# First layer of a four-layer perceiver: from two lanes of tiles to one program of streams, with GpSimd dividing and the values stationary

**Profiler page.** One profiled execution on the slowest core, in us unless ns is written; L12 is line 12 of the kernel. 1 busy time (PEld: TensorE's weight loads), 2 busy tenths in 40 slices (PEclk: granted clock), 3 DMA queues, 4 the chain that ended last, 5 costly groups with the idle time before them and its releaser, 6 DMA issues. The chain is left out here.

```text
span 2335.2 us, 25212 instructions
## 1 busy us (share of the span) xinstructions
PE 1739.6 (74%) x9334; PEld 1280.8 (55%) x9334; DVE 872.2 (37%) x2915; ACT 628.1 (27%) x1433; POOL 189.7 (8%) x192
## 2 busy tenths in 40 slices
PE   4988888896299748823799989839997367753994
PEld 3775657575277525512466656627886245542773
DVE  5244454434310145686355532310011444451111
ACT  1322324232022014424344433302221122221210
POOL 0000000000300122300122000020000100002002
PEclk9789999877599869955788869959999565555997
DMA  4010000102534130000000000034543200013342
GB/s 197 1 44 1 24 21 1 44 1 81 211 129 149 58 74 27 1 0 24 13 19 28 1 1 1 1 144 166 172 169 127 66 19 19 1 39 111 110 136 82
DMA packets 58780, 146.63 MB, mean 63 GB/s; under 512 B 16069, under 2 KB 40674, under 8 KB 50082
## 3 DMA queue, kind: packets, MB, share of 16 engines
q1 hardware_dynamic: 54050, 132.43, 16.6%
q0 software_dynamic: 4608, 12.59, 1.7%
HBM read 124.09 MB, written 20.89 MB: 62 GB/s over the span
## 5 line engine op out<-in xcount | busy, mean ns | idle before, releaser
L344 PE MATMUL PS<-work 128*128 128x256 f32 (+6 forms) x2880 | 607.6, 373 | 18.1 <-PEq L269 10.9
L344 PEld LDWEIGHTS PS<-work 128*128 128x128 f32 (+2 forms) x2880 | 485.6, 190 | 139.7 <-issue 37.1
L344 PE MATMUL PS<-params,work 128*128 128x256 f32 (+1 forms) x928 | 223.0, 393 | 21.8 <-DVE X L1434 19.6
L1179 ACT ACTIVATE work<-PS,work 128x256 f32<-128x256 f32 (+2 forms) x248 | 121.8, 491 | 378.0 <-PE PS L344 378.0
L344 PEld LDWEIGHTS PS<-params,work 128*128 128x128 f32 x928 | 171.5, 212 | 63.0 <-issue 34.5
L344 PE MATMUL PS<-work,params 128*128 128x128 f32 (+4 forms) x416 | 134.9, 490 | 22.5 <-DMA work<-ctxT 16.7
L950 POOL DMA_INDIRECT slots_in<-XN_all,work x48 | 50.4, 1049 | 1134.8 <-DVE work L1071 1121.1
L344 PE MATMUL PS<-params,XNT_all 128*128 128x512 f32 x256 | 124.0, 641 | 24.9 <-DVE work L691 24.3
L1197 DVE TENSOR_TENSOR work<-PS,work 128x256 f32<-128x256 f32 (+2 forms) x78 | 33.0, 423 | 256.3 <-PE PS L344 256.3
L1187 DVE COPY work<-PS 128x256 f32<-128x256 f32 (+2 forms) x56 | 22.3, 440 | 256.1 <-PE PS L917 256.1
L344 PEld LDWEIGHTS PS<-work,params 128*128 128x128 f32 (+2 forms) x416 | 77.5, 229 | 53.9 <-issue 29.7
(11 more groups left out here) (348 smaller groups left out, 2368.8 us busy)
## 6 DMA issues: line engine op xcount, KB each, us to landing
work<-l2f_experts SPq DMA_DIRECT2D x28, 1024.0 KB, 5.3
work<-l0f_experts SPq DMA_DIRECT2D x14, 1024.0 KB, 5.3
work<-l3f_experts SPq DMA_DIRECT2D x14, 1024.0 KB, 5.2
slots_out<-work SPq DMA_DIRECT2D x68, 128.0 KB
work<-ctxT SPq DMA_DIRECT2D x16, 512.0 KB
work<-slots_in SPq DMA_DIRECT2D x62, 128.0 KB, 2.1
params<-params_a SPq DMA_DIRECT2D x1, 5696.0 KB, 21.9
params<-params_e SPq DMA_DIRECT2D x1, 4354.0 KB, 30.2
```

The costliest lines, as they stand in the source:

```text
L344: last = nc.tensor.matmul(out_, lhsT(i), rhs(i), start=(first and i == 0), stop=(last_ and i == n - 1))
L1179: nc.scalar.activation(HT[n % 2][:, j, :], PS[:, k % 4 * 512:k % 4 * 512 + size], ACT.Gelu, bias=B1[n % 2][:, j:j + 1]).then_inc(S("gelu"), 1)
```

**Starting point.**

| what | value |
| --- | --- |
| median of 3 runs | 2310.37 us (2307.36 to 2322.16) |
| span of the profiled execution | 2335.2 us |
| TensorE busy over the span | 1739.6 us (74%) |
| VectorE, ScalarE, GpSimd busy | 872.2, 628.1, 189.7 us |
| layer 0's first two parts in the trace | from 0 to about 572 us |

**Reference program.**

```python
xn = layer_norm(_layernorm(x), ln_g, ln_b)          # the "twice" of the kernel
cn = layer_norm(context, cln_g, cln_b)
q = heads(xn @ Wq) * 64 ** -0.5                     # 16 heads of 64
k, v = jnp.split(cn @ Wkv, 2, axis=-1)              # one k and one v for all heads
attn = jax.nn.softmax(jnp.einsum('bhid,bjd->bhij', q, k) + mask[:, None], axis=-1)
out = join(jnp.einsum('bhij,bjd->bhid', attn, v)) @ Wout
val, gate = jnp.split(xn @ W1, 2, axis=-1)
x = x + out + jax.nn.silu(gate) * val @ W2

xn = _layernorm(x)
q, k, v = jnp.split(xn @ w_qkv.T, 3, axis=-1)
att = jax.nn.softmax(q @ k.T / 16, axis=-1)
y = jnp.einsum('bqk,bvd->bqd', att, v) @ w_fc.T + b_fc   # sums of att times sums of v
x = x + layer_norm(xn + y, gamma, beta)
```

**Patch.** The first block, its barrier and the two lanes go. One program takes their place:

- x is loaded and normed in two halves of 4 tiles; parameters come in seven pieces, in the order of their use.
- Queries are made for 4 tiles at a time (512 moving columns). The hidden layer is computed transposed, so it needs no transposes.
- The context's norm, transposes, keys and values of all tiles run between the chunks of the hidden layer, ahead of all attention.
- Attention has 32 units of 1,024 scores a token. Mask and scores are added, then a maximum with negation: four VectorE instructions for the two halves. VectorE takes the reciprocals of the sums, and GpSimd multiplies the probabilities by them, in place, before the transposes. In the mix the values are stationary (64 columns) and 128 columns of probabilities move, so the mix comes out transposed. Scores are issued three units ahead, over four buffers.
- The score's and the mix's matmuls alternate between the two halves of the array's rows, and of its columns.
- In self attention the query and key weights are folded into one matrix, and value and output weights into another; three sets of tiles (4, 2, 2) pass through it, the first set beside the attention units.

```diff
+    ("l0a_bfc", P, (D,)), ("l0a_gamma", P, (D,)), ("l0a_beta", P, (D,)),
 ]
...
+    def bank(n):
+        return PS[:, 512 * n:512 * n + 512]
...
+    class Banks:
+        def __init__(self, pe, count):
+            self.pe, self.reader = pe, [None] * count
+        def wait(self, n):
+            if self.reader[n]:
+                self.pe.wait_ge(*self.reader[n])
+        def until(self, n, sem, count):
+            self.reader[n] = sem, count
...
+    SM0 = [work(4, KEYS) for _ in range(4)]
+    PT0 = [CTXT0[0].rearrange("p a b -> p (a b)"), CTXT0[1].rearrange("p a b -> p (a b)")]
...
+    def a_sync(sp):
+        sp.dma_start(X[:, 0:4, :], dram["x"][:, 0:4, :]).then_inc(S("x 0"), 16)
+        for n in (0,):
+            sp.dma_start(PARAM[:, CUTS_OF_A[n]:CUTS_OF_A[n + 1]], dram["params_a"][:, CUTS_OF_A[n]:CUTS_OF_A[n + 1]])\
+                .then_inc(A_LOADED[n], 16)
+        sp.dma_start(CONST[:], dram["consts"]).then_inc(S("consts"), 16)
+        sp.dma_start(X[:, 4:8, :], dram["x"][:, 4:8, :]).then_inc(S("x 1"), 16)
+        for n in (1, 2):
+            sp.dma_start(PARAM[:, CUTS_OF_A[n]:CUTS_OF_A[n + 1]], dram["params_a"][:, CUTS_OF_A[n]:CUTS_OF_A[n + 1]])\
+                .then_inc(A_LOADED[n], 16)
...
+    def a_vector(dve):
+        c = Chain(dve, S("vector"))
+        nc.vector.memset(W1Q[:], 0.0).then_inc(S("zeros"), 1)
+        def first_norm(g):
+            dve.wait_ge(S(f"x {g}"), 16)
+            for t in HALVES[g].tiles:
+                c.go(nc.vector.bn_stats(AllTiles.bn[:, t, :], X[:, t, :]))
+            tiles_rstd(c, HALVES[g], twice=True)
+            if g == 0:
+                dve.wait_ge(A_LOADED[0], 16)
+            for t in HALVES[g].tiles:
+                c.go(nc.vector.scalar_tensor_tensor(XNA[:, t, :], X[:, t, :], AllTiles.mean_var[:, t, 0:1], A["l0x_ln_g"],
+                                                    ALU.subtract, ALU.mult))
+            c.settle()
+            for t in HALVES[g].tiles:
+                nc.vector.scalar_tensor_tensor(XNA[:, t, :], XNA[:, t, :], AllTiles.rstd[:, t:t + 1], A["l0x_ln_b"],
+                                               ALU.mult, ALU.add).then_inc(S("x normed"), 1)
...
+        def gate(n):
+            g, chunk = n // HB, n % HB
+            hidden = HIDDEN_T[g][:, chunk, :]
+            dve.wait_ge(S("tanh"), n + 1)
+            c.do(nc.vector.scalar_tensor_tensor(hidden, TANH0[n % 2], 1.0, bank(2 * (n % 2) + 1), ALU.add, ALU.mult))
+            nc.vector.scalar_tensor_tensor(hidden, hidden, 0.5, bank(2 * (n % 2)), ALU.mult, ALU.mult)\
+                .then_inc(S("gated"), 1)
...
+        def least(u):
+            t, k = u // 4, u % 4
+            if k == 0:
+                dve.wait_ge(S(f"mask {t % 2}"), 16 * (t // 2 + 1))
+            dve.wait_ge(S("scores"), u + 1)
+            if u >= 4:
+                dve.wait_ge(S("turned"), 2 * (u - 3))
+            for r in range(2):
+                part = SM0[u % 4][:, 2 * r:2 * r + 2, :]
+                nc.vector.tensor_tensor(part, bank(r).rearrange("p (b k) -> p b k", k=KEYS),
+                                        MASK0[t % 2].rearrange("p (b k) -> p b k", k=KEYS), ALU.add).then_inc(S("masked"), 1)
+                dve.wait_ge(S("masked"), 2 * u + r + 1)
+                nc.vector.tensor_reduce(LEAST0[u % 4][:, 2 * r:2 * r + 2], part, AX, ALU.max, negate=True)\
+                    .then_inc(S("least"), 1)
+        def reciprocal(u):
+            dve.wait_ge(S("exp"), 4 * (u + 1))
+            nc.vector.reciprocal(RECS0[u % 4][:], SUMS0[u % 4][:]).then_inc(S("recs"), 1)
+        def keep_mix(u):
+            dve.wait_ge(S("mixed"), u + 1)
+            nc.vector.tensor_copy(OT0[u % 2].rearrange("p (r b q) -> p b r q", r=2, b=2),
+                                  bank(4)[:, 0:D].rearrange("p (b r q) -> p b r q", r=2, b=2)).then_inc(S("mix kept"), 1)
...
+        def self_attention(s):
+            group = SETS[s]
+            n, cols = group.count, group.cols
+            tiles_rstd(c, group)
+            for t in group.tiles:
+                nc.vector.tensor_scalar(XN_ALL[:, t, :], X[:, t, :], AllTiles.mean_var[:, t, 0:1], AllTiles.rstd[:, t:t + 1],
+                                        ALU.subtract, ALU.mult).then_inc(S("l0a normed"), 1)
+            yield
+            dve.wait_ge(S("l0a xnT"), DC * (s + 1))
...
+        aside = [self_attention(s) for s in range(len(SETS))]
+        for w in range(3, A_UNITS + 6):
+            if w < A_UNITS:
+                least(w)
+            if w <= A_UNITS:
+                reciprocal(w - 1)
+            if 0 <= w - 4 < A_UNITS:
+                keep_mix(w - 4)
+            if w >= 9 and (w - 6) % 4 == 3:
+                residual((w - 6) // 4)
+            for s in STEPS_ASIDE.get(w, ()):
+                next(aside[s])
+        in_turn(aside[2], aside[1])
...
+        def exps(u):
+            for n in range(4):
+                act.wait_ge(S("least"), 2 * u + n // 2 + 1)
+                nc.scalar.activation(SM0[u % 4][:, n, :], SM0[u % 4][:, n, :], ACT.Exp, bias=LEAST0[u % 4][:, n:n + 1],
+                                     accum_out=SUMS0[u % 4][:, n:n + 1]).then_inc(S("exp"), 1)
+        def keep_turned(u):
+            for r in range(2):
+                act.wait_ge(S("turned"), 2 * u + r + 1)
+                if u >= 2:
+                    act.wait_ge(S("mixed"), u - 1)
+                nc.scalar.copy(PT0[u % 2][:, 512 * r:512 * (r + 1)], bank(2 + r)).then_inc(S("probsT"), 1)
...
+        for w in range(A_UNITS + 3):
+            if w >= 3:
+                keep_turned(w - 3)
+            if w < A_UNITS:
+                exps(w)
+            if w in SCALAR_ASIDE:
+                aside(*SCALAR_ASIDE[w])
...
+        def hidden(n):
+            g, chunk = n // HB, n % HB
+            for m in range(2):
+                at = 2 * (n % 2) + m
+                banks.wait(at)
+                last = product(bank(at), lambda i: A["l0x_w1"][:, i, columns_of(m, chunk):columns_of(m, chunk) + P],
+                               lambda i: XNT_ALL[:, i, HALVES[g].tokens], DC)
+                banks.until(at, S("gated"), n + 1)
+            last.then_inc(S("hidden"), 1)
...
+        def fold():
+            pe.wait_ge(S("weights kept"), 3)
+            for n, (at, left) in enumerate(((5, 0), (6, 2))):
+                banks.wait(at)
+                for j in range(DC):
+                    last = product(bank(at)[:, j * D:(j + 1) * D], lambda i: NATURAL[:, left, i, j * P:(j + 1) * P],
+                                   lambda i: A["l0a_wfc"][:, i, :] if n else NATURAL[:, 1, i, :], DC)
+                last.then_inc(S("folded"), 1)
+                banks.until(at, S("folds kept"), n + 1)
+        pe.wait_ge(S("consts"), 16)
...
+        def scores(u):
+            t, k = u // 4, u % 4
+            if k == 0:
+                pe.wait_ge(S("k kept"), t + 1)
+            for b in range(2):
+                for r in range(2):
+                    if b == 0:
+                        banks.wait(r)
+                    rows = slice(64 * r, 64 * r + 64)
+                    last = nc.tensor.matmul(bank(r)[:, KEYS * b:KEYS * (b + 1)],
+                                            QT0[rows, 2 * t + b, 2 * k:2 * k + 2, :].rearrange("p s q -> p (s q)"),
+                                            KT0[rows, t, KEYS * b:KEYS * (b + 1)], start=True, stop=True)
+            last.then_inc(S("scores"), 1)
+            for r in range(2):
+                banks.until(r, S("masked"), 2 * u + r + 1)
+        def turn(u):
+            for r in range(2):
+                pe.wait_ge(S("probs"), 2 * u + r + 1)
+                banks.wait(2 + r)
+                for n in range(4):
+                    last = nc.tensor.transpose(bank(2 + r)[:, n * P:(n + 1) * P],
+                                               SM0[u % 4][:, 2 * r + n // 2, n % 2 * P:(n % 2 + 1) * P], ident)
+                last.then_inc(S("turned"), 1)
+                banks.until(2 + r, S("probsT"), 2 * u + r + 1)
+        def mix(u):
+            t = u // 4
+            pe.wait_ge(S("probsT"), 2 * u + 2)
+            if u == 0:
+                pe.wait_ge(S("v kept"), TILES)
+            banks.wait(4)
+            pt = PT0[u % 2].rearrange("p (r n s q) -> p r n s q", r=2, n=4, s=2)
+            for b in range(2):
+                for half_ in range(2):
+                    for s in range(2):
+                        n = 2 * b + half_
+                        last = nc.tensor.matmul(
+                            bank(4)[64 * s:64 * s + 64, P * b:P * (b + 1)].rearrange("p (r q) -> p r q", r=2),
+                            V0[:, t, 64 * n:64 * n + 64], pt[:, :, n, s, :], start=(half_ == 0), stop=(half_ == 1))
+            last.then_inc(S("mixed"), 1)
+            banks.until(4, S("mix kept"), u + 1)
+        def project(u):
+            t, k = u // 4, u % 4
+            pe.wait_ge(S("mix kept"), u + 1)
+            if k == 0:
+                banks.wait(5)
+            for r in range(2):
```

(235 more changed lines are left out.)

276 lines of the change are left out of this document (194 added, 82 removed).

**Estimate beforehand.** TensorE was taken to bound the rewritten stage: 430 us work + 14 start + 25 end + 15 bubbles = 484 instead of 572 us, gaining 88. With 10 for overlap, 2310 - 98 = 2212 us, range 2165 to 2262 us.

**Outcome.** The edit saved 6.6% of the run time.

The changed kernel takes 2165.87 us (median of four, 2161.68 to 2176.17) against 2316.26 us for the kernel before on the same chip; the ratio is 0.9338, with 0.9276 to 0.94 as its interval. That is about 150 us less, where 98 were forecast.

What follows compares the result with a forecast made beforehand.

Steps and rivals of the forecast that it cites:

- TensorE bounds the stage: Rewritten stage: TensorE, busy 469 of 572 us, sets the pace; about 430 us of its work would remain, 6.8 us a unit.
- The mix was priced as if its products ran one after the other: Attention's mix with values stationary: 0.27 us for each of 256 products, 69 us in all instead of 80.1.
- Overlap was counted at 10 us: Products on alternate halves of TensorE's array: running together would add 10 to 30 us of gain, of which 10 was counted.
- The removed transposes: TensorE in the rewritten stage: transposes of the hidden layer, 8.5 us, and of the mix, 12.2 us, go away.
- folding the weights of self attention: TensorE's work in self attention: folded weights were estimated to remove another 10 us.
- Idle time: TensorE's waits in the rewritten stage: 14 us at the start, 25 at the end, 15 of bubbles between, instead of 103.
- The rival, a chain through GpSimd: Attention units: chain through VectorE, ScalarE and GpSimd sets 10.5 us a unit, 118 us more, ending at 2330 us; no separate chance.

**Why the prediction was right in its direction and too small in its size.**

**The outcome.** The kernel gained 150 us where 98 were forecast. By the ratio of 0.9338 that is about 2157 us on the 2310 us from which the forecast started, below its range of 2165 to 2262 us. The main cause of the gain is that TensorE, which paces most of the stage, has some 98 us less work at full clock (406 to 308 us). The largest part of that are score and mix products that run two at a time on the two halves of the array: 49 us by the whole stage (357 less 308), 55 by the single unit. With all of them kept on one half (half of them then computed from other operands), a unit's scores and mix took 3.82 instead of 2.09 us, TensorE's busy time over the units grew from 142.9 to 184.9 us, and the stage from 393.9 to 422.7 us; the kernel took 2187.5 instead of 2165.9 us. On top of the smaller work came a higher granted clock (47 us, by the two traces) and less idle time (35 us).

**The clock was left out of the sum: the largest step that failed.** The forecast carried TensorE's busy time of before over as if it were work: 469 us less some 42 for what was removed (8.5 and 12.2 of transposes, 10 by the folded weights, 11 of the mix), about 430 us, and then 10 for overlap. The kernel with all products on one half tests that sum without overlap. TensorE was busy for 368 us in it and idle for 53, where 54 were forecast; its work at full clock, about 357 us, is 49 us less than before. So the removed work and the idle time were about right, and what is missing from the 430 us is mostly the clock: it cost 63 us of busy time before (469 - 406), 11 us there (368 - 357) and 16 us in the changed kernel (324 - 308). TensorE's mean clock was 0.87 from 20 to 540 us before, and 0.96 from 20 to 352 us after. In the kernel before a longer stretch at 1.2 GHz followed on a stretch that was only partly filled:

```profile
77.60:81.00 3.40, 3.08 (x16) 2.24 (x14) 3.22 (x7) 1.18 (x5) 0.00 (x0) 1.00 0.00 0
81.00:84.40 3.40, 2.41 (x17) 2.06 (x16) 2.77 (x6) 3.12 (x11) 0.00 (x0) 0.99 0.00 0
84.40:118.50 34.10, 33.93 (x118) 26.85 (x116) 11.07 (x22) 11.63 (x38) 0.00 (x0) 0.50 0.00 1
118.50:135.00 16.50, 15.89 (x90) 11.88 (x88) 8.82 (x17) 6.61 (x22) 0.00 (x0) 1.00 0.00 0
```

The 34 busy us in this stretch are 17 us of work. A second one like it stands later in the stage, so the two make up 34 of the 63 us:

```profile
480.40:514.50 34.10, 33.93 (x118) 26.85 (x116) 11.07 (x22) 11.66 (x38) 0.00 (x0) 0.50 0.00 0
```

The program of streams has no such stretch in its stage. The Trainium skill says in "TensorE: Matmul & The Clock Gate", "What's actually happening", that the array's clock is gated by how busy TensorE has recently been; both traces agree, in that every fall shown here stands behind idle time. Why some falls last 3.4 us and these 34.1 is left open: it was not tried. Nor was the clock changed by itself in any run: the 47 us rest on one trace of each kernel, and that of before is of an execution 19 us over its median, so they may be too many by about as much.

**TensorE bounds the stage: right in the main.** It was busy 469 of 572 us before and 324 of 392 after. Between 241 and 245 us it ran without a gap, 4.02 us a unit, where 6.8 were forecast. But its work is not the time of the stage one for one: with the score and the mix products each grouped by half, the mix took 0.49 us more in each of 32 units, some 15 us of work, and the stage 0.7 us more.

**The mix was priced as if its products ran one after the other: wrong.** The forecast was 0.27 us a product and 69 us in all, and kept the scores at 79 us. Measured were 35.0 and 40.6 us. As a price without overlap the 69 us were fair: on one half a unit's mix took 1.89 us, 60 us in 32 units at full clock, and 69 us at the 0.87 of before are 60 too. Two facts decide. First, the old mix with 128 stationary columns took 0.129 us an instruction, and a new product of 128 moving columns on one half 0.118 us (1.89 us / 16), so stationary values alone gain little. Second, with the outputs on alternate column halves, two products go at once, 0.064 us an instruction. The turned mix is what makes the second column half usable. The Trainium skill names this step in "TensorEngine Tiling (Array Packing)", "When to Use Tiling": with a moving operand of at most 64 columns, swap the operands and tile the columns by two. The trace agrees: pairs start 7 ns apart, and 16 instructions take the time that 8 did. The scores did not overlap in the kernel before (four instructions held TensorE for 1.06 us): both score products of one of its units lie on the same half of the rows, and other work follows them.

**Overlap was counted at 10 us: mis-sized, it is 49 to 55 us of work and 29 of the stage.** It had been treated as a doubt, though the change alternates the halves of the array in every unit. What it moved on the clock on the wall was less than the work: the stage grew by 28.8 us without it, because the denser TensorE kept its full clock (0.99 instead of 0.94) and its waits for VectorE shrank from 21.7 to 13.6 us.

**The removed transposes: right.** 20.7 us of before (8.5 and 12.2) are gone, and hidden layer and mix are made transposed. What folding the weights of self attention saved, put at 10 us, no run shows apart.

**Idle time: near in sum, wrong in place.** 14 us at the start, 25 at the end and 15 between were forecast, 54 in all; 16.6, 19.3 and 31.6 were measured, 67.5 in all. Nothing but TensorE was to set a unit's pace; but at each tile's first projection TensorE waited for VectorE's addition to x, 21.7 us in seven waits, as VectorE had the next maximum ahead of it in its order. With that addition one unit earlier the wait vanished and the kernel took 2131.1 us. This order costs the change about 27 us of its stage.

**The rival, a chain through GpSimd: it did not happen.** That chain was to become the pace because GpSimd and VectorE slow each other. GpSimd's multiplication took 1.04 us, as forecast, two of them in a unit of 4.02 us, and VectorE's maximum took 686 ns with GpSimd busy as with GpSimd idle. With the division on VectorE the stage was 22.9 us longer and the kernel took 2182.8 us. So GpSimd's part is worth its place: VectorE would otherwise be the pace, at 4.38 us a unit in which it had no idle time.

**What to carry to other kernels.**

Price products that fill only half of the array by whether they can stand on two halves at once: when rows or columns in use are at most 64, look at whether a swap of operands makes the other half usable. Multiply busy time by the granted clock before adding it up, and ask which gaps let the clock fall; a wait of 4 us here brought 3.4 us at the lower level behind it, and taking out seven waits of 21.7 us shortened the stage by 26.6 us. When one engine's program is written as fixed steps, check for each bank which instruction frees it and what stands ahead of that in the other engine's order.

**What the runs showed that was not expected.**

- Grouping the products by half did not undo their overlap: scores stayed at 1.14 us a unit with four instructions of one half ahead of four of the other, and with eight ahead of eight the mix kept part of it (1.58 us, against 1.09 alternating and 1.96 on one half).
- Less work on TensorE came back in part as a lower clock and longer waits, and more work was in part absorbed: 42 us more busy time made the stage 28.8 us longer.
- The code behind the stage is the same in all the changed kernels, and its length in the profiled executions was between 1750.6 us (2117.9 - 367.3) and 1773.1 us (2167.0 - 393.9). Differences under about 20 us of whole time are better read from the stage.
